# The input stage of the delta-rule layer, cut by quarters of the tokens instead of halves

**Trace summary.** One profiled execution on the slowest core, in us unless ns is written; L12 is line 12 of the kernel. 1 busy time (PEld: TensorE's weight loads), 2 busy tenths in 40 slices (PEclk: granted clock), 3 DMA queues, 4 the chain that ended last, 5 costly groups with the idle time before them and its releaser, 6 DMA issues. The chain is left out here.

```text
span 1258.0 us, 24563 instructions
## 1 busy us (share of the span) xinstructions
PE 1056.0 (84%) x9576; PEld 827.7 (66%) x9576; DVE 605.2 (48%) x1274; ACT 482.2 (38%) x992; POOL 450.5 (36%) x516
## 2 busy tenths in 40 slices
PE   3999999999998998599999624586599999588996
PEld 1776776767766875499999601343488889455574
DVE  5233332333322337577777446757243434457544
ACT  3344434444343024377777402244223232133221
POOL 2233223332232121566767077100555661131500
PEclk8999999999999998799999865797699999798899
DMA  4100000000002010478777253000000000620671
GB/s 175 38 26 13 13 25 13 25 13 13 25 1 87 25 34 0 110 212 235 223 217 231 71 183 92 16 1 1 1 3 4 3 3 4 170 89 6 208 233 48
DMA packets 51183, 90.81 MB, mean 72 GB/s; under 512 B 8673, under 2 KB 29730, under 8 KB 50722
## 3 DMA queue, kind: packets, MB, share of 16 engines
q1 hardware_dynamic: 28704, 52.73, 13.2%
q0 software_dynamic: 7680, 21.24, 7.1%
q10 hardware_dynamic: 14722, 15.74, 3.5%
HBM read 73.68 MB, written 16.01 MB: 71 GB/s over the span
## 5 line engine op out<-in xcount | busy, mean ns | idle before, releaser
L579 POOL TENSOR_TENSOR pr<-pr,inv 128x128 f32<-128x128 f32 (+3 forms) x128 | 88.1, 719 | 228.3 <-DVE inv L538 228.3
L1207 POOL DMA_INDIRECT xe<-h_rows,ids x90 | 105.1, 1167 | 41.9 <-POOL ids L1203 23.6
L532 DVE TENSOR_REDUCE nmax<-ps 128x1 f32<-128x512 f32 (+3 forms) x128 | 57.0, 487 | 113.3 <-PE ps L451 113.3
L626 ACT ACTIVATE pr<-ps,nmax 128x512 f32<-128x512 f32 (+3 forms) x128 | 66.4, 526 | 82.2 <-DVE nmax L532 82.0
L483 PE MATMUL ps<-pt,h 128*128 128x512 f32 (+3 forms) x256 | 75.5, 438 | 11.5 <-DVE pt L545 10.4
L448 PE MATMUL ps<-kT,qT 128*128 128x512 f32 (+3 forms) x256 | 84.9, 454 | 0.0
L483 PEld LDWEIGHTS ps<-pt,h 128*128 128x128 f32 x256 | 47.2, 189 | 41.8 <-issue 29.6
L269 POOL TENSOR_TENSOR h<-h,mod 128x256 f32<-128x256 f32 x32 | 25.8, 825 | 135.8 <-DVE h L262 135.8
L355 PE MATMUL ps<-xT_s,wgu_s 128*128 128x384 f32 (+1 forms) x192 | 67.6, 352 | 1.2 <-issue 1.2
L356 PE MATMUL ps<-xT_s,wgu_s 128*128 128x384 f32 (+1 forms) x192 | 65.0, 338 | 0.0
L357 PE MATMUL ps<-xT_s,wgu_s 128*128 128x384 f32 (+1 forms) x192 | 64.8, 337 | 0.0
(11 more groups left out here) (309 smaller groups left out, 2641.8 us busy)
## 6 DMA issues: line engine op xcount, KB each, us to landing
y_rows<-ye ACTq DMA_DIRECT2D x32, 384.0 KB, 5.9
wgu<-in_w_gu SPq DMA_DIRECT2D x32, 368.0 KB, 4.7
wgu<-in_w_gu SPq DMA_DIRECT2D x32, 352.0 KB
w<-in_w_qkv SPq DMA_DIRECT2D x16, 384.0 KB, 3.0
wd<-in_w_down SPq DMA_DIRECT2D x32, 176.0 KB
wd<-in_w_down SPq DMA_DIRECT2D x32, 128.0 KB, 5.0
wm<-in_wmod ACTq DMA_DIRECT2D x6, 512.0 KB, 8.7
h_rows<-h SPq DMA_DIRECT2D x2, 1024.0 KB, 4.5
```

What stands on the lines that cost most here:

```text
L532: last = nc.vector.tensor_reduce(nmax[:, b, q:q + 1], k.ps[:, S0 + n, col:col + (q + 1) * P], axis=X, op=ALU.max, negate=True)
L579: last = nc.gpsimd.tensor_tensor(s, s, inv[:, b, q:q + 1].broadcast_to([P, (q + 1) * P]), ALU.mult)
L626: last = nc.scalar.activation(pr[:, b, at[q][0]:at[q][1]], k.ps[:, S0 + n, col:col + (q + 1) * P], ACT.Exp, bias=nmax[:, b, q:q + 1], accu ...
L1207: nc.gpsimd.indirect_dma_start(out=xe[:, slot, s], out_offset=None, in_=h_dram, in_offset=bass.IndirectOffsetOnAxis(ap=ids[:, slot, s:s + ...
```

**Timings so far.**

| what | value |
|---|---|
| median of 3 runs | 1260.11 us |
| the profiled execution | 1259.76 us, span 1258.0 us, mean granted clock 0.919 |
| busy: TensorE, VectorE, ScalarE, GpSimd | 1056.0, 605.2, 482.2, 450.5 us |
| same, in 790 to 800 us of the span (10 us) | 6.49, 7.30, 2.66, 0.00 us, granted clock 0.75 |
| same, in 810 to 820 us | 4.29, 7.50, 3.67, 3.09 us, granted clock 0.50 |
| same, in 840 to 850 us | 8.67, 6.48, 6.68, 0.00 us, granted clock 1.00 |

**Task.**

```python
y = jnp.sum(y_tok.reshape(T, TOP_K, D) * topk_w[..., None], axis=1)   # six expert rows of each token
x = x + gate_mlp * (y + sh)                  # sh: the shared expert
h = _layernorm(x) * (1 + scale) + shift      # the modulation of the next layer
q, k, v = (_short_conv(h @ W.T, conv_w) for W, conv_w in ...)   # 4 taps along time, then silu; 768 channels
gate, a, b = h @ Wg.T, h @ Wa.T, h @ Wb.T    # 384 + 6 + 6 channels
g = -exp(A_log) * softplus(a + dt_bias)      # decay, beta = sigmoid(b), q and k by their l2 norms
```

**Modification.** The six rows of a token tile are summed on TensorE: VectorE builds for each tile six 128x128 diagonal matrices of the routing weights, and seven float32 matmuls (one with the identity for the shared expert's rows) accumulate in PSUM; VectorE only applies the gate and adds `x`. The norm is computed by groups of two tiles. ScalarE normalizes the rows; scale and shift, computed a second time as columns by small matmuls, are applied by ScalarE when it copies the transposed rows out of PSUM, so GpSimd adds no shift. Units have 128 channels instead of 96, so 24 instead of 32, six for each quarter of the tokens. The sum and norm of the next quarter stand between the units of a quarter. The first stage of the program gets the same form of norm (by halves). The block that cleared semaphores is dropped: SyncE clears those of finished stages inside later stages.

```diff
-CH = 96
+CH = P
 NCH = QKV // CH
...
-def renew(nc):
-    with nc.Block() as block:
-        @block.sync
-        def _(sp):
-            for n, _, sems in SEMS:
-                for s in sems[n:]:
-                    sp.sem_clear(s)
-    for n, guards, _ in reversed(SEMS):
+def retire(sp, stages):
+    for n, _, sems in stages:
+        for s in sems[n:]:
+            sp.sem_clear(s)
+def release(stages):
+    for n, guards, _ in reversed(stages):
         for g in reversed(guards[n:]):
             g.__exit__(None, None, None)
-    SEMS.clear()
...
+    def tensor_cols(self, pe):
+        pe.wait_ge(self.silu_done, 1)
+        pe.wait_ge(self.w_in[0], 16)
+        for row in range(2):
+            for kd in range(KT):
+                at = (row * KT + kd) * B
+                for kt in range(KT):
+                    last = self.nc.tensor.matmul(self.k.ps[:, self.col_bank, at:at + B],
+                                                 self.wm[:, kt, row * D + kd * P:row * D + (kd + 1) * P],
+                                                 self.ct[:, kt], start=kt == 0, stop=kt == KT - 1)
+        last.then_inc(self.cols_full, 1)
+    def vector_cols(self, dve):
+        dve.wait_ge(self.cols_full, 1)
+        n = KT * B
+        for row in range(2):
+            self.nc.vector.tensor_scalar_add(self.cols[:, row].rearrange("p k b -> p (k b)"),
+                                             self.k.ps[:, self.col_bank, row * n:(row + 1) * n], float(row)
+                                             ).then_inc(self.cols_done, 1)
...
+class NormByTime:
...
+    def scalar_root(self, act, g):
+        s = slice(g * self.group, (g + 1) * self.group)
+        act.wait_ge(self.moments, g + 1)
+        self.nc.scalar.activation(self.rt[:, s], self.rt[:, s], ACT.Sqrt).then_inc(self.root, 1)
+    def vector_inverse(self, dve, step, g):
+        v, s = self.nc.vector, slice(g * self.group, (g + 1) * self.group)
+        dve.wait_ge(self.root, g + 1)
+        step(v.reciprocal(self.rt[:, s], self.rt[:, s]))
+        v.scalar_tensor_tensor(self.nm[:, s], self.mv[:, s, 0], -1.0, self.rt[:, s], ALU.mult, ALU.mult
+                               ).then_inc(self.inverse, 1)
+    def scalar_shape(self, act, g):
+        act.wait_ge(self.inverse, g + 1)
+        for t in self.tiles(g):
+            self.nc.scalar.activation(self.k.h[:, t], self.k.x[:, t], ACT.Identity, bias=self.nm[:, t:t + 1],
+                                      scale=self.rt[:, t:t + 1]).then_inc(self.scaled, 1)
+    def tensor_transpose(self, pe, g):
+        if g >= len(self.places):
+            pe.wait_ge(self.hT_used, KT * B * (g - len(self.places) + 1))
+        for kt in range(KT):
+            o = self.transposed(g, kt)
+            for q, t in enumerate(self.tiles(g)):
+                if kt == 0:
+                    pe.wait_ge(self.scaled, t + 1)
+                last = self.nc.tensor.transpose(o[:, q * P:(q + 1) * P], self.k.h[:, t, kt * P:(kt + 1) * P],
+                                                self.k.identf)
+            last.then_inc(self.hT_full, 1)
+    def scalar_evacuate(self, act, g):
+        if g == 0:
+            act.wait_ge(self.mod.cols_done, 2)
+        n = self.group * J
+        at = self.halo + g * n
+        for kt in range(KT):
+            act.wait_ge(self.hT_full, (g + 1) * KT if self.one_bank else g * KT + kt + 1)
+            src = self.transposed(g, kt).rearrange("p (t b j) -> p t b j", b=B, j=J)
+            for b in range(B):
+                self.nc.scalar.activation(self.k.by_time(self.halo)[:, kt, b, at:at + n].rearrange("p (t j) -> p t j", j=J),
+                                          src[:, :, b], ACT.Identity, bias=self.mod.cols[:, 0, kt, b:b + 1],
+                                          scale=self.mod.cols[:, 1, kt, b:b + 1]).then_inc(self.hT_used, 1)
...
+        norm = NormByTime(nc, k, ctx, norm_sems, mod, TB, 0, [[(4, 0), (5, 0)], [(6, 0), (7, 0)]])
...
+                    norm.scalar_shape(act, half)
                 for half in range(2):
                     norm.scalar_evacuate(act, half)
+                mod.scalar_rows(act)
             @block.tensor
             def _(pe):
+                pe.wait_ge(const_in, 32)
+                norm.tensor_transpose(pe, 0)
+                mod.tensor_cols(pe)
+                norm.tensor_transpose(pe, 1)
                 mod.tensor_rows(pe)
-                pe.wait_ge(const_in, 32)
-                for half in range(2):
-                    norm.tensor_transpose(pe, half)
             @block.vector
             def _(dve):
                 step = Steps(dve, dve_step)
                 dve.wait_ge(x_in, 16)
-                norm.vector_moments(step, 0)
+                for half in range(2):
+                    norm.vector_moments(step, half)
+                for half in range(2):
+                    norm.vector_inverse(dve, step, half)
                 mod.vector_repeat(dve)
-                norm.vector_moments(step, 1)
-                mod.vector_scale(dve, step, 1)
-                for half in range(2):
-                    norm.vector_scale(dve, step, half)
+                mod.vector_cols(dve)
                 mod.vector_rest(dve, step)
-            @block.gpsimd
-            def _(pool):
-                for half in range(2):
-                    norm.gpsimd_shift(pool, half)
...
+                retire(sp, finished)
                 with sp.Fori(1, E // WS) as turn:
...
         self.rows = ctx.enter_context(sbuf(nc, "rows", [P, self.BUFS, TOPK, D], F32))
+        self.diag = ctx.enter_context(sbuf(nc, "diag", [P, NT, TOPK, P], F32))
         self.acc = ctx.enter_context(sbuf(nc, "acc", [P, 2, D], F32))
     def gpsimd_tile(self, pool, t):
         if t >= self.BUFS:
-            pool.wait_ge(self.tile_done, t - self.BUFS + 1)
+            pool.wait_ge(self.sum_full, t - self.BUFS + 1)
         for c in range(TOPK):
             self.nc.gpsimd.indirect_dma_start(
                 out=self.rows[:, t % self.BUFS, c], out_offset=None, in_=self.y_dram,
                 in_offset=bass.IndirectOffsetOnAxis(ap=self.k.slot[:, t, c:c + 1], axis=0),
             ).then_inc(self.g_in[t % self.BUFS], 16)
+    def vector_weights(self, t):
+        shape = [P, TOPK, P]
+        self.nc.vector.tensor_tensor(self.diag[:, t], self.k.identf.unsqueeze(1).broadcast_to(shape),
+                                     self.k.wk[:, t].unsqueeze(2).broadcast_to(shape), ALU.mult
+                                     ).then_inc(self.diag_done, 1)
+    def tensor_tile(self, pe, t):
+        o = self.k.ps[:, self.bank + t % 2, 0:D]
+        if t >= 2:
+            pe.wait_ge(self.sum_used, t - 1)
+        self.nc.tensor.matmul(o, self.k.identf, self.k.sh[:, t], start=True, stop=False)
+        pe.wait_ge(self.diag_done, t + 1)
+        pe.wait_ge(self.g_in[t % self.BUFS], 16 * TOPK * (t // self.BUFS + 1))
+        for c in range(TOPK):
+            last = self.nc.tensor.matmul(o, self.diag[:, t, c], self.rows[:, t % self.BUFS, c], start=False,
+                                         stop=c == TOPK - 1)
+        last.then_inc(self.sum_full, 1)
     def vector_tile(self, dve, step, t):
         v, k, acc = self.nc.vector, self.k, self.acc[:, t % 2]
-        dve.wait_ge(self.g_in[t % self.BUFS], 16 * TOPK * (t // self.BUFS + 1))
-        for c in range(TOPK):
-            step(v.scalar_tensor_tensor(acc, self.rows[:, t % self.BUFS, c], k.wk[:, t, c:c + 1],
-                                        k.sh[:, t] if c == 0 else acc, ALU.mult, ALU.add))
-        step(v.tensor_tensor(acc, acc, k.mod[:, self.n, 5 * D:6 * D], ALU.mult))
+        dve.wait_ge(self.sum_full, t + 1)
+        v.tensor_tensor(acc, k.ps[:, self.bank + t % 2, 0:D], k.mod[:, self.n, 5 * D:6 * D], ALU.mult
+                        ).then_inc(self.sum_used, 1)
+        dve.wait_ge(self.sum_used, t + 1)
         step(v.tensor_tensor(k.x[:, t], k.x[:, t], acc, ALU.add))
-        dve.sem_inc(self.tile_done, 1)
...
+        SUM, XB, TBK, GB, NB, CUM = 0, 2, 4, 6, 7, 0
+        combine = Combine(nc, k, ctx, combine_sems, 0, y_dram, SUM)
+        mod = Modulation(nc, k, ctx, mod_sems, 1, GB, (XB, XB + 1))
+        norm = NormByTime(nc, k, ctx, norm_sems, mod, 2, HALO, [[(NB, kt * 2 * P) for kt in range(KT)]])
...
+                mod.tensor_cols(pe)
                 mod.tensor_rows(pe)
+                combine.tensor_tile(pe, 0)
+                combine.tensor_tile(pe, 1)
+                norm.tensor_transpose(pe, 0)
                 pe.wait_ge(w_in, 32)
-                for half in range(2):
-                    norm.tensor_transpose(pe, half)
-                    pe.wait_ge(norm.hT_used, KT * (half + 1))
-                    if half == 0:
-                        pe.wait_ge(zero_done, 1)
-                        pe.wait_ge(mod.rows_used, mod.CHUNKS)
-                    for m in range(half * UH, (half + 1) * UH):
+                pe.wait_ge(zero_done, 1)
+                pe.wait_ge(mod.cols_done, 2)
```

(193 more changed lines are left out.)

78 lines of the change are left out of this document (42 added, 36 removed).

**Effect.** The edit saved 2.3% of the run time.

| | before | after |
|---|---|---|
| median | 1260.07 us (1257.19 to 1262.46, 4 runs) | 1230.80 us (1229.53 to 1230.94, 4 runs) |
| ratio | | 0.9766, 95% interval 0.9745 to 0.9788 |
| span of the profiled execution | 1258.0 us | 1227.7 us |
| mean granted clock | 0.919 | 0.939 |

The account below looks back on a forecast made before the run. No engine is full; a chain alternating between TensorE, ScalarE and VectorE sets the stage's time. It ends at 757 + 75 + 18 + 4 = 854 us against 882, 28 us less: 1232 us, range 1210 to 1246 us.

Parts of the forecast that it names:

- an earlier first projection: Front of the stage: first projection near 757 us instead of 776.08, from two tiles instead of four and the dropped block.
- a dropped block: Gap before the stage's first operation: dropping the clearing block takes 3 us, an estimate, off 8.5 us.
- fewer units: Chain of units: 1.86 us each whatever the width in channels, so a quarter has 11.2 us of units instead of 14.9.
- 16 for the two tiles alone: Front: gathers take 8.2 us a tile, so needing two tiles, not four, brings the first projection about 16 us earlier.
- The landing of the store: Gap after the experts' last store: the store must land anyway, so only 3 of 8.5 us were counted as gain.
- The sums: Quarters: two tiles of seven matmuls on TensorE, 28 records of some 0.28 us, add 7.8 us between the projections.
- the 25 us forecast: Length of each of the first three quarters: units 11.2 us, sums 7.8 and about 6 of other work.
- some 6 us of other work: Each quarter: gates, norm, square root, transposes and copies add about 6 us, part of it a bubble between quarters.
- the last quarter with the closing work: End of the stage: 18 us for the last quarter plus 4 us of closing work beyond the units.
- the modulation rows: First stage: the norm gets shorter but the modulation rows behind it come later, so the effect was counted as nothing.

**Why the prediction was right, and which of its terms were not.**

The prediction said 1232 us with a range of 1210 to 1246; the kernel takes 1230.8. That it came so close is luck: terms that were wrong in both directions cancelled, as shown below. Its direction and its three sources (an earlier first projection, a dropped block, fewer units) are shown by runs. No one of them carries the whole; the largest is the width of the units.

**The main cause: fewer units in a chain.** The prediction counted 1.86 us for each unit that falls away, whatever its width. Putting 96 channels back into the changed kernel cost 15.9 us for eight units; giving 128 channels to the kernel before, and nothing else, took 15.4 us off its median (12.1 us in its profile). A unit goes from TensorE to ScalarE to VectorE and back, and its longer steps go by its 256 time steps and not by its channels: a projection takes 1.12 to 1.15 us and the three vector operations 1.51 to 1.52 us at either width; only the transposes back (from 0.55 to 0.66 us) and the silu (from 0.33 to 0.38 us) grow. This part was right.

**The earlier start.** The prediction put the first projection near 757 us, because two tiles of gathers and not four must be there. It came at 755.04 us, 15.6 us sooner after the stage's start than before, and the prediction had 16 for the two tiles alone. With the first norm held back until four tiles were summed it came 11.5 us later, and the kernel took 1239.96 us, 9.2 more. So the two tiles are most of it; the other 4 us come with something else, by the trace the other form of norm. In the kernel before, GpSimd added the shift only when it came to it between gathers:

```profile
769.49 0.95 POOL L1674 DMA_INDIRECT rows<-y_rows,slot  x1 [0.30 <-issue]
770.46 3.56 POOL L269 TENSOR_TENSOR h<-h,mod 128x256 f32<-128x256 f32 x4
774.17 0.96 POOL L1674 DMA_INDIRECT rows<-y_rows,slot  x1 [0.16 <-issue]
```

The first rows that it shifts were ready on VectorE at 766.5 us. Now ScalarE does that at the copy. That this wait is the other 4 us was read from the trace and not tried alone.

**The dropped block.** Estimated at 3 us, it is worth 5 to 5.5: with the block put back the kernel took 1236.04 us, and the gap behind the last store grew from 3.1 to 8.6 us. The landing of the store, to which the prediction gave the larger share of the gap, is inside the 3.1 us that remain.

**The sums: the term that was wrong.** The prediction charged the quarters 7.8 us each for the sums on TensorE, somewhat more than they take there (a tile's shared row and six expert rows take 0.59 and 2.75 us, 6.7 us for two tiles; the third quarter has only one). With five of the six rows left out, which removes some 18 us of TensorE's work over eight tiles (five sixths of 2.75 us each), the kernel took 1224.07 us, only 6.7 less; the quarters with sums became shorter by 1.1, −0.1 and 0.3 us. In the first of them the reason can be read. With the rows left out, the fourth projection starts 8.1 us behind the first instead of 10.2, but TensorE then waits 1.65 us for VectorE, which applies the gate and takes the norm's moments before the next convolution; the sixth projection starts 13.2 us behind the first instead of 14.0, and after the wait TensorE goes on at the lower clock for a time (the quarter has 0.92 instead of 1.00). So the sums stand mostly beside other steps of the chain and cost about 1 us of the quarter. The other two quarters do not show it as cleanly: there an operation of the norm on VectorE stood still for 2.0 and 0.8 us while GpSimd squared `qkv`, which it does not do in the changed kernel, and the lower clock followed. Without that the sums might show a few us more; no run separates it.

On VectorE the sums are not free: with the six rows summed there again the kernel took 1242.89 us, 12.1 more, although VectorE was then no more than 77% busy in any of the three quarters. There they stand in front of the next convolution; TensorE ran dry for up to 7.8 us and came back at the lower clock. About 3.9 us of this, an estimate from the two operations that took 3.06 and 1.78 us instead of 0.485, is again VectorE standing still beside GpSimd's square. So moving the sums is the second largest part, and the prediction counted it only as a cost.

**What made the total right all the same.** Charged too much for sums, the three quarters should have come out far shorter than the 25 us forecast; they took 22.2, 23.9 and 21.8. What they have instead is a stretch at each border between quarters in which the chain of units stands, which the prediction had inside some 6 us of other work. In the changed kernel's timeline VectorE waits there for 4.5 to 6.5 us:

```profile
777.47 0.43 DVE L1796 TENSOR_TENSOR acc<-ps,mod 128x256 f32<-128x256 f32 x1 [4.48 <-PE ps L1789]
...
797.58 1.50 ACT L314 ACTIVATE hT<-ps,cols 128x128 f32<-128x128 f32 x4
798.21 3.08 PE L1789 MATMUL ps<-rows,diag 128*128 128x256 f32 x12
801.12 1.05 PE L1866 MATMUL ps<-hT,wq 128*128 128x262 f32 x4
801.33 0.42 DVE L1796 TENSOR_TENSOR acc<-ps,mod 128x256 f32<-128x256 f32 x1 [6.11 <-PE ps L1789]
...
825.60 1.52 DVE L2012 SCALAR_TENSOR_TENSOR cv<-ps,cw,cv 128x256 f32<-128x256 f32 x3 [6.54 <-ACT cv L1949]
```

The kernel before had one such border, in the middle, with a wait of 4.0 us on VectorE. It paid for that border earlier as well: in the first half TensorE waits 10.4 us while VectorE sums the last tile and normalizes the second half:

```profile
815.71 0.91 PE L1764 MATMUL ps<-cf,cv 96*64 96x96 f32 x8 [10.41 <-DVE cv L1883]
...
834.93 1.51 DVE L1883 SCALAR_TENSOR_TENSOR cv<-ps,cw,cv 96x256 f32<-96x256 f32 x3 [4.02 <-ACT cv L1824]
```

From the last convolution of one quarter to the first of the next it takes 6.0, 7.6 and 6.5 us, 20 us for three borders. This is not the sum at the border: with five of six rows left out it is still 5.8, 5.9 and 4.6 us. And the last quarter with the closing work took 29.9 us, where 22 were forecast: in it the decay's polynomial stands in VectorE's order ahead of a convolution, TensorE waits 5.3 us for it and goes on at the lower clock:

```profile
840.94 0.66 PE L1898 MATMUL ps<-g,cf 128*128 128x48 f32 x2 [5.31 <-DVE g L2069]
...
842.34 2.12 PE L1866 MATMUL ps<-hT,wq 128*128 128x262 f32 x4
```

So the errors cancelled: three quarters were 7 us shorter than forecast (67.9 against 75), the last 8 us longer. The forecast of the total was right; its terms for the sums and for the last quarter were not.

**What stays open.** Taken back one at a time, the four parts cost 15.9 + 12.1 + 9.2 + 5.2 = 42.4 us, while the change is worth 29.3. Either they overlap or something in the change costs about 13 us. Two more borders than before, 16 us longer in all by the waits at the borders in the two timelines, would be of that size, but the 10.4 us that the kernel before lost in its first half speak against counting all of it. That is argued from the traces; no run had the other parts without the borders. The first stage, which got the new norm too, gains nothing: the attention's first product starts at 32.74 us instead of 32.51. The copies of the normed rows end at 20.7 us instead of 25.9, but the modulation rows end at 26.3 instead of 26.1, and the next stage starts behind them, as the prediction had it.

**What to carry to other kernels.**

Where a stage is a chain of small units that hops between engines, count the units: filling them to all 128 partitions took 12 to 15 us off here and made a unit's steps hardly longer. Ask of moved work not how long it takes on the new engine but whether the chain waits for it there: some 18 us of matmuls on TensorE gave back 6.7 us when they were left out, while the same sums in VectorE's order cost 12. Ask, too, what GpSimd does at that moment: a part of both numbers is VectorE standing still beside it. And price the borders of a finer split: at each the chain of units stood here for 6 to 7.6 us.

**What the runs showed of the hardware.**

With less work TensorE ran at a lower clock. With five of six expert rows left out, the granted clock of the second quarter was 0.79 instead of 0.93, and that quarter took 23.9 us, as long as with them (23.8), though a stop of VectorE has its part in that; with all sums on VectorE the three quarters had 0.87, 0.78 and 0.68. In both of these kernels TensorE waited for VectorE, for 3.7 and 7.8 us in the second quarter, before it went on at the lower level. The Trainium skill, "TensorE: Matmul & The Clock Gate", section "What's actually happening", says that the throttled clock is the default and that activity releases it; these numbers agree with it.

VectorE stood still beside GpSimd. With the sums on VectorE, five operations that take 2.57 us took 5.14 us from 788.05 us on, while GpSimd squared `qkv` for 2.74 us. They were not all slower: one took 3.06 us and the others 0.485, as the view of their source line from 788.0 to 793.3 us shows (duration min/median/max in ns):

```profile
L1797 DVE SCALAR_TENSOR_TENSOR acc<-rows,wk,acc x5: 485/485/3060, 788.0 to 792.7; 128x256 f32<-128x256 f32 x5
```

So nearly the whole length of the square was lost, and in the third quarter 1.3 us to a square of 1.47. In the changed kernel GpSimd's square at 789.67 us slows nothing: the six convolution steps beside it take 3.20 us, as many take 3.19 elsewhere.

```profile
789.11 3.20 DVE L2012 SCALAR_TENSOR_TENSOR cv<-ps,cw,cv 128x256 f32<-128x256 f32 x6
...
789.67 2.74 POOL L1940 TENSOR_TENSOR osq<-qkv 128x1536 f32<-128x1536 f32 x1 [9.51 <-ACT qkv L1955]
```

The convolution reads one tensor from PSUM; the sums read two from SBUF. The Trainium skill, "GPSIMD Engine Reference", section "8. Key points", says that GpSimd shares its SBUF interfaces with VectorE and that VectorE's operations with two SBUF inputs, or in a mode that uses two ports, contend with it; the two cases agree with it. A third case has one SBUF input, of 128x2 elements: with five of six rows left out it took 2.20 us instead of 0.17 and ended as the square did. In which mode it ran no trace here shows.
